# Graph attention on one core: one batch of twenty value steps each fourth unit, reciprocals behind the score chunks

**Trace summary.** The page is one execution under the profiler, slowest core; times in us unless marked ns, Lnnn a source line. Parts: engine busy times, 40 slices in busy tenths (PEclk is TensorE's granted clock), DMA queues, the critical chain, the costliest instruction groups (busy, mean ns, idle before and its releaser), DMA issues. The chain is left out here.

```text
span 1205.4 us, 19781 instructions
## 1 busy us (share of the span) xinstructions
PE 1066.6 (88%) x6706; PEld 880.6 (73%) x6706; DVE 752.6 (62%) x2410; ACT 582.0 (48%) x1085; POOL 429.9 (36%) x479
## 2 busy tenths in 40 slices
PE   4768898996989999999899499988999999989953
PEld 2455666775778888888698499777888888869842
DVE  5435746541767777777577531076777777757788
ACT  5451221221656666666524223365666666652445
POOL 5345545520434444444112200043444444411304
PEclk9789999998999999999999799999999999999975
DMA  8114010138841212123300452484121212321303
GB/s 169 56 63 150 22 42 22 42 87 194 204 104 35 56 36 57 35 44 111 106 1 23 134 117 55 99 192 107 35 56 36 56 35 44 111 80 22 69 2 86
DMA packets 52292, 90.22 MB, mean 75 GB/s; under 512 B 15714, under 2 KB 34014, under 8 KB 51944
## 3 DMA queue, kind: packets, MB, share of 16 engines
q1 hardware_dynamic: 52200, 89.04, 30.4%
HBM read 36.50 MB, written 21.61 MB: 48 GB/s over the span
## 5 line engine op out<-in xcount | busy, mean ns | idle before, releaser
L952 POOL TENSOR_SCALAR probs<-probs,mass_inv 125x1250 f32<-125x1250 f32 x160 | 210.7, 1317 | 349.1 <-DVE mass_inv L1077 349.1
L972 PE MATMUL banks<-k_stack,q_stack 128*125 128x416 f32 (+1 forms) x960 | 298.7, 397 | 11.7 <-DMA q_stack<-q_split 6.2
L1068 DVE CUSTOM_DVE_ANT_0 probs<-banks,scores_bias 125x416 f32<-125x416 f32 (+1 forms) x480 | 267.3, 583 | 62.5 <-PE banks L972 58.2
L986 PE MATMUL banks<-ident,probs 125*125 125x125 f32 x1600 | 260.0, 277 | 7.5 <-DVE probs_t L1059 5.5
L986 PEld LDWEIGHTS banks<-ident,probs 125*125 125x125 f32 x1600 | 242.6, 189 | 30.8 <-issue 22.2
L1038 ACT ACTIVATE probs<-probs,neg_peak 125x1250 f32<-125x1250 f32 x160 | 213.4, 1334 | 53.8 <-DVE neg_peak L1091 53.8
L1027 ACT ACTIVATE probs_t<-banks 125x500 f32<-125x500 f32 x320 | 152.3, 477 | 116.8 <-PE banks L986 116.8
L1001 PE MATMUL banks<-probs_t,v_pair 125*64 125x250 f32 x1600 | 186.2, 379 | 0.9 <-ACT probs_t L1027 0.9
L972 PEld LDWEIGHTS banks<-k_stack,q_stack 128*125 128x125 f32 x960 | 147.1, 191 | 40.1 <-issue 18.9
L1001 PEld LDWEIGHTS banks<-probs_t,v_pair 125*64 125x64 f32 x1600 | 107.5, 136 | 54.3 <-ACT probs_t L1027 1.3
L734 DVE TENSOR_SCALAR onehot_src<-iota,e_col 125x1250 bf16<-125x1250 f16 x180 | 97.5, 583 | 78.4 <-PE banks L821 71.7
(11 more groups left out here) (245 smaller groups left out, 1446.8 us busy)
## 6 DMA issues: line engine op xcount, KB each, us to landing
q_stack<-q_split SPq DMA_DIRECT2D x160, 125.0 KB, 2.3
scores_bias<-edge_bias SPq DMA_DIRECT2D x8, 1171.9 KB
edge_bias<-bias_row SPq DMA_DIRECT2D x10, 585.9 KB
k_stack<-k_hi SPq DMA_DIRECT2D x16, 312.5 KB, 5.3
k_stack<-k_lo SPq DMA_DIRECT2D x16, 312.5 KB, 5.8
resid<-residual SPq DMA_DIRECT2D x2, 2500.0 KB, 10.2
values<-v_stage SPq DMA_DIRECT2D x2, 2400.0 KB
residual<-t SPq DMA_DIRECT2D x4, 625.0 KB, 2.9
```

The source lines that it names most:

```text
L952: nc.gpsimd.tensor_scalar(probs[:, u % 4, :], probs[:, u % 4, :], mass_inv[:, u % 4:u % 4 + 1], 1.0, ALU.mult, ALU.mult).then_inc(att["pro ...
L972: mm = nc.tensor.matmul(pb[0:NT, t % 5, 0:sn], q_stack[:, n % 2, half, part, tile * NT:(tile + 1) * NT], k_stack[:, head * N + s0:head * N ...
L986: mm = nc.tensor.transpose(pb[0:NT, 5 + t % 2, j * NT:(j + 1) * NT], probs[:, u % 4, (j0 + j) * NT:(j0 + j + 1) * NT], ident[0:NT, 0:NT])
L1068: nc.vector.tensor_tensor_reduce(out=probs[:, slot % 4, s0:s0 + sn], in0=pb[0:NT, t % 5, 0:sn], in1=scores_bias[:, (n % GROUPS) * GROUP + ...
```

**Timings so far.**

| what | value |
|---|---|
| time, median of 3 runs | 1207.82 us (1202.48 to 1207.92) |
| the profiled execution: its own time | 1207.14 us |
| its span in the trace | 1205.4 us |
| PE busy | 1066.6 us (88%) |
| VectorE busy | 752.6 us (62%) |
| ScalarE busy | 582.0 us (48%) |
| GpSimd busy | 429.9 us (36%) |
| granted TensorE clock, mean | 0.953 |

**Task.**

```python
q = ((x @ Wq[l].T + bq[l]) * scaling).reshape(n, H, DH)      # n 1250, H 8, DH 64
k = (x @ Wk[l].T).reshape(n, H, DH)
v = (x @ Wv[l].T).reshape(n, H, DH)
scores = jnp.einsum('ehd,ehd->eh', q[tgt], k[srcidx])
m = jax.ops.segment_max(scores, tgt, num_segments=n)
p = jnp.exp(scores - m[tgt])
s = jax.ops.segment_sum(p, tgt, num_segments=n)
w = p / (s[tgt] + 1e-16)
agg = jax.ops.segment_sum(w[:, :, None] * v[srcidx], tgt, num_segments=n)
```

**Modification.** The batch table then has one entry: all twenty value steps of a group are issued behind the slot in which, before, the first ten were. The number of slots and ScalarE's copy of the result follow from the table. On VectorE, the two small operations that turn the mass of the unit before into its reciprocal move from ahead of the second and third score chunk of a slot to behind them, ahead of the reduction that gives the row's negative peak.

```diff
         T_LAG, PV_LAG = 3, 7
-        PV_BATCHES = {0: range(0, TILES), 2: range(TILES, 2 * TILES)}
+        PV_BATCHES = {0: range(0, 2 * TILES)}
         SLOTS = 4 * (PASSES - 1) + PV_LAG + max(PV_BATCHES) + 1
...
                         if 0 <= u < UNITS:
                             bring(1, u, copy, PARTS)
+                        if slot < UNITS:
+                            scored(slot, 1)
+                            scored(slot, 2)
                         if 0 <= slot - 1 < UNITS:
                             inverted(slot - 1)
                         if slot < UNITS:
-                            scored(slot, 1)
-                            scored(slot, 2)
                             dve.wait_ge(att["s_free"], 5 + 3 * slot + 3)
                             nc.vector.tensor_reduce(neg_peak[:, slot % 4:slot % 4 + 1], peak[:, slot % 4, :], AX.X, ALU.max,
                                                     negate=True).then_inc(att["neg_peak"], 1)
```

**Forecast.** TensorE was taken to set the attention stage's pace: 10.00 us of slots plus a 3.78 us batch make 13.78 us a group, 0.32 us under 14.10. Over 40 groups that saves 13 us: about 1195 us, range 1174 to 1215.

**After the run.** Change in run time: +0.75%.

The kernel became slower: 1215.47 us (median of 4 runs, 1213.76 to 1215.66) against 1207.53 us, a ratio of 1.0075 with a 95% interval of 1.0055 to 1.0095. The forecast was 1195 us in a range of 1174 to 1215. The profiled execution took 1213.76 us, with a span of 1212.0 us.

The account below looks back on a forecast made before the run.

Parts of the forecast that it names:

- a gain per group: Attention stage: a group of four slots and one batch takes 13.78 us, 0.32 us under 14.10; 13 us over 40 groups.
- the stop of 0.38 us behind a batch: TensorE behind the value steps: a 0.38 us wait for VectorE's peak, from a VectorE loop of 3.05 us.
- The slots: Four slots without a break behind the batch: two at TensorE's 2.30 us, two at VectorE's 2.70 us, 10.00 us together.
- VectorE's copies of transposes: With two transpose banks, TensorE runs about one slot ahead, then waits for VectorE's copy; likely cause of the 0.20 us stop.
- the moved reciprocals take a wait off the path: VectorE's loop: with reciprocals behind the chunks the exponent runs under them, and its 0.40 us wait mostly goes.
- The rival, that VectorE sets all four slots: Four slots at 2.70 us: 14.58 us a group, 0.48 us more, 1227 us; chance 0.20 for slower by over 0.5%.

**Why the prediction was wrong.**

The prediction said 1195 us, faster; measured were 1215.47 us, a ratio of 1.0075 (1.0055 to 1.0095).

**The main cause of the slower time, the start of the layer, stood in no term.** The forecast multiplied a gain per group by 40 groups. With one batch per group, though, ScalarE's copy of the first group's result also moves two slots earlier, in front of work that TensorE needs. This copy must wait until the staged values have been stored: in the first layer ScalarE was held 10.33 us, and TensorE waited 5.46 us for it. With that copy alone put back two slots, the kernel took 1199.42 us, 0.9937 (0.9919 to 0.9955) of the kernel before. So without this side effect the change would have been faster by 0.6%. The starts as a whole took as long as before (55.06 and 53.17 us to the third group's batch, against 54.77 and 53.85 us), because the rest of the change gained there about what the copy cost.

**The step that failed within the sum is the stop of 0.38 us behind a batch.** The prediction read it as a wait for VectorE, took the batch as 1.89 us (3.78 us for twenty steps), and dropped both stops of a group. It is the tail of the batch's own matmuls. With the reciprocals moved alone, VectorE had been idle 1.34 us and the 0.38 us was unchanged; the batch of twenty lasts 4.00 + 0.38 = 4.38 us. Two batches of ten had cost 2 x 2.27 = 4.54 us, so one boundary less saves 0.16 us of this, not 0.76 us.

**The slots were sized well, with the right engine but another path.** The prediction counted two slots at TensorE's rate, 2.30 us, and two at VectorE's, 2.70 us: 10.00 us. Measured were 2.25, 2.36, 2.63 and 2.59 us, 9.83 us in all. VectorE did set the last two, with work that left no gap over 0.04 us and took 2.43 to 2.55 us a unit. But TensorE does not wait there for VectorE's copies of transposes, as the prediction had it. Its waits of 0.49 and 0.28 us end 0.06 us behind GpSimd, which waits for the moved reciprocals; only the wait of 0.21 us follows a VectorE copy. 9.83 + 4.38 = 14.21 us a group, against 14.08 us before: 0.13 us more instead of 0.32 us less. Over 40 groups that is 18 us between forecast and result. So the sum fails without the copy as well, and the 1199.42 us with the copy put back are near the forecast by luck: they come from the starts of the layers (49.19 and 47.79 us against 54.77 and 53.85 us before), not from the groups.

**That the moved reciprocals take a wait off the path was right, but of another place.** In the steady state the period stayed 7.04 us when they were moved alone. They gained 3.8 us in the start of each layer, where slots follow each other without value steps; that kernel took 1200.84 us (0.9951, 0.9935 to 0.9967).

**The rival, that VectorE sets all four slots, did not come in.** Only the last two of the four slots were long. The batch of twenty with the reciprocals at their old place came nearest to it: there the loop from peak to peak through VectorE and ScalarE took 3.05 us, a group 15.28 us, and the kernel 1253.43 us (1.0399, 1.037 to 1.0428). That the move of the reciprocals pays for the long batch did not occur in the prediction.

What stays open: the tail of the first layer cost 3.1 us more than before in the one trace of the kernel after, 2.6 us of it at a lower clock. When ScalarE took the exponent of a layer's last unit ahead of its copy of the batch's result, the tail was 15.14 us and the kernel 1211.14 us (1.0043, 1.0026 to 1.006), but how often the clock falls there was not measured.

**What to carry to other kernels.**

When a schedule table changes, list every instruction whose place follows from it, and ask of each what it waits for in the first and the last round, not only in the steady state; an in-order engine is held by the earliest of them. Idle time in the row of weight loads need not be a stop of TensorE, as the 0.38 us behind each batch showed: measure a batch from its first load to the next work's first load, and look whether the engine named as releaser had really just finished. And a longer batch on the bounding engine gives the others one long rest and then a longer sprint, so both their work for a unit (2.43 to 2.55 us of VectorE here) and the round trip through them (3.05 us with the reciprocals at their old place) must fit into one slot of the bounding engine (2.3 us).

**What the runs showed of the hardware that was not expected.**

After TensorE had waited 5.46 us, its granted clock was 0.50 from 329 to 333 us and 1.00 from 334 us on; the score matmuls took 1.04 us in place of 0.62 us for a pair. In the first layer's tail, where TensorE waited 0.60 us and also paused several times for copies, the clock averaged 0.71 between 592 and 599 us (0.50 to 596 us, 1.00 behind it), and the last batch took 6.22 us in place of 4.45 us. With the two reciprocal operations placed between the second and the third score chunk instead, the trace has the same waits there, but the clock stayed at 1.00 and the batch took 4.45 us. What made the clock fall in the one and not in the other is not known. The row with the lower clock:

```profile
592.00:599.00 7.00, 6.22 (x40) 3.58 (x40) 0.02 (x1) 0.68 (x2) 0.00 (x0) 0.71 0.01 2
```
